# The convolution sublayer's expert combination: weighed on GpSimd, folded by three additions on VectorE

## The chip, the cores and the metric

The kernel runs on one core of a Trainium2 chip. The core has five engines with a queue of instructions each: PE (matrix products), VectorE (DVE), ScalarE (ACT), GpSimd (POOL) and SyncE (SP), which only starts transfers here. Each engine works through its queue in order; between engines only semaphores hold. The metric is the time of one execution on the device in microseconds, the median of several runs.

## The reference, cut to what matters

Twelve sublayers follow one another, each with a residual and a layer norm. The change lies in the ninth, `L2_ffn`, over 8192 tokens of width 128:

```python
x1 = x + transpose(silu(pointwise(depthwise_conv(x))))
logits = x1 @ router_w.T + router_b
top_v, top_i = lax.top_k(logits, 2)
rw = sum(one_hot(top_i, 8) * softmax(top_v)[..., None])       # 8 weights a token, 6 of them zero
ye = silu(einsum('bsd,eod->bseo', x1, expert_w) + expert_b)   # 8 experts, 128 outputs each
combined = einsum('bse,bseo->bso', rw, ye)
z = x1 + combined @ out_w.T + out_b
h = norm_w * z / sqrt(mean(z * z) + 1e-6)
y = h + gelu(h @ ff_down_w.T + ff_down_b) @ ff_up_w.T + ff_up_b
```

The line `combined` is what the change computes in another way: for every token the outputs of all eight experts are weighed and summed.

## The kernel before, in words

The tokens are cut into 16 chunks (`CHUNKS`) of 512, each of four tiles (`PER`) of 128 tokens. The sublayer is a software pipeline. Each engine has a list of stages with a lag, and `staged` runs turns i = -5, -4, ...: in turn i a stage with lag l works on chunk i - l, in the order of the list. So the list sets the order of an engine's queue, and a stage with lag 0 works in turn i on chunk i, one with lag -1 on chunk i + 1, one with lag 2 on chunk i - 2. The next sublayer (`L3_attn`) is joined to the same lists 19 turns later.

The stages that matter, with the lines of the kernel before. PE: `experts` (L3205, L3208) multiplies a tile by all eight experts in two halves of four, each half in a PSUM bank of its own, `expert_bank[0]` and `[1]`; `turn_combined` (L3220) transposes the combination; `turn_h` (L3246); `output` (L3229 to L3234) forms z; `route` (L3192) the router's logits. ScalarE: `experts_silu` (L3305) takes a half out of its bank into `expert_out`, which has room for two chunks, so that chunk c may be written when chunk c - 2 has been combined (the wait on `comb_done`); `copy_combined` (L3291); `square` (L3318), the squares of z. VectorE: `convolve` (L3061, L3064), `mix_two` (L3098 to L3112), which turns the two best experts into eight weights, `add_pointwise` (L3071), `combine` (L3126, L3128), `rank` (L3076 to L3092), `mean_square` (L3136), `residual` (L3144, L599, L603). GpSimd: `rms` (L3376, L3380), the reciprocal root of the mean square; `rows_with_residual` (L3361, L3364, L3370), three row operations on 128x512; `inverse_std` (L611, L613, L3387, L3392).

`combine` before: for each of the eight experts and each of the four tiles one VectorE instruction on 128x128, that multiplies by the token's weight and, from the second expert on, adds to the sum. The order of VectorE's turn is convolve, mix_two, add_pointwise, combine, rank, mean_square, residual; that of PE's turn begins with down_product, turn_combined, pointwise_product, route, experts (tiles 0 and 1), turn_h, output.

## Time and profile before

| What | Value |
|---|---|
| median of three runs | 3421.12 us (3420.46 to 3427.17) |
| the profiled execution, its own time | 3423.6 us |
| its span in the trace | 3421.9 us |
| granted PE clock, mean over the span | 0.904 of full |
| the sublayer's combinations, first to last start | 2408.5 to 2670.9 us of the span |
| busy over the whole span | PE 82%, VectorE 64%, ScalarE 53%, GpSimd 54% |

The shares of the whole span are means over twelve sublayers with different limits; what the change meets is read from the sublayer's own stretch. Busy times of PE count pipelined matmuls with modelled ends. The granted clock is 1.00 for 2.4 GHz and 0.50 for 1.2 GHz.

### The profile page before, as it was taken

What the parts mean: (1) busy time and instruction counts of PE and PEld (TensorE: products, weight loads), DVE (VectorE), ACT (ScalarE), POOL (GpSimd) and SP (SyncE); (2) the same over time, 40 slices, a digit from 0 to 9 for tenths busy, and PEclk for the clock granted to TensorE, in tenths of its full rate; (3) what the DMA queues carried; (4) which work ended last, traced back from release to release, by engine and by line L of the source; (5) the groups of instructions that cost most, each with busy time, mean ns of one, the idle gap of its engine ahead of it and who ended that gap; (6) DMA issues with size and microseconds to landing.
All of it is one profiled execution on the core that took longest, in us unless ns stands there. A gap on an engine that the chain in (4) does not pass through costs nothing. (4 is left out here: it accounts for less than half of the span.)

```text
span 3421.9 us, 83261 instructions
## 1 busy us (share of the span) xinstructions
PE 2788.9 (82%) x28622; PEld 1985.3 (58%) x28638; DVE 2187.4 (64%) x5986; ACT 1819.9 (53%) x3448; POOL 1835.7 (54%) x1742
## 2 busy tenths in 40 slices
PE   2999868978888799826459998996888679996993
PEld 2999746745556466514336665554444446665993
DVE  3122466577887588751458887777899777886124
ACT  0555456445555566502136665775566776662551
POOL 5742764357776555444665546664043755554626
PEclk9999989999998899955579999997999899997997
DMA  9887621101101121117411112221000011222784
GB/s 334 266 260 241 199 60 14 4 27 39 42 37 38 55 75 64 53 51 194 124 44 51 61 47 79 93 77 43 1 1 1 3 26 58 78 67 76 249 254 124
DMA packets 321561, 308.86 MB, mean 90 GB/s; under 512 B 110950, under 2 KB 244489, under 8 KB 320908
## 3 DMA queue, kind: packets, MB, share of 16 engines
q1 hardware_dynamic: 279644, 255.42, 24.3%
q0 software_dynamic: 16384, 33.59, 3.2%
q10 hardware_dynamic: 25264, 16.40, 1.6%
q8 instruction: 152, 2.49, 0.3%
q14 instruction: 117, 0.96, 0.1%
HBM read 167.28 MB, written 60.69 MB: 67 GB/s over the span
## 5 line engine op out<-in xcount | busy, mean ns | idle before, releaser
L956 DVE TENSOR_TENSOR moe_first_tile_y<-moe_first_out_ps,moe_first_expert_w 128x256 f32<-128x256 f32 x85 | 35.9, 424 | 245.4 <-PE moe_first_out_ps L1092 245.4
L1911 POOL TENSOR_TENSOR causal_k_blocks<-causal_k_T,headmask 128x1024 f32<-128x1024 f32 x64 | 121.3, 1898 | 96.0 <-PE causal_scores L1517 94.2
L1911 POOL TENSOR_TENSOR alibi_k_blocks<-alibi_k_T,headmask 128x1024 f32<-128x1024 f32 x64 | 121.2, 1896 | 91.5 <-PE alibi_scores L1517 90.1
L814 POOL DMA_INDIRECT moe_first_token_y<-slot_y,moe_first_slots x128 | 125.3, 979 | 82.3 <-DMA slot_y<-moe_first_tile_y 44.0
L1092 PEld LDWEIGHTS moe_first_out_ps<-moe_first_expert_w,moe_first_hid 128*128 128x128 f32 x1360 | 164.9, 192 | 4.3
L1092 PE MATMUL moe_first_out_ps<-moe_first_expert_w,moe_first_hid 128*128 128x128 f32 x1360 | 165.2, 275 | 0.0
L1911 POOL TENSOR_TENSOR full_k_blocks<-full_k_T,headmask 128x1024 f32<-128x1024 f32 x64 | 120.7, 1896 | 82.0 <-PE full_scores L1517 80.2
L1165 POOL DMA_INDIRECT slot_x<-x_tok,moe_first_slots x128 | 123.1, 962 | 66.3 <-issue 38.1
L3205 PE MATMUL L_ffn_experts<-weights_odd,x_T 128*128 128x512 f32 x256 | 139.7, 629 | 13.7 <-ACT L_ffn_expert_out L3305 12.6
L1911 POOL TENSOR_TENSOR keys_k_blocks<-keys_k_T,headmask 128x1024 f32<-128x1024 f32 x64 | 120.8, 1898 | 44.9 <-PE keys_scores L1517 43.8
L3128 DVE SCALAR_TENSOR_TENSOR L_ffn_combined<-L_ffn_expert_out,L_ffn_mix,L_ffn_combined 128x128 f32<-128x128 f32 x448 | 139.0, 372 | 4.0
L1911 POOL TENSOR_TENSOR diff_k_blocks<-diff_k_T,headmask 128x1024 f32<-128x1024 f32 x64 | 121.5, 1911 | 10.2 <-POOL diff_k_T L1898 5.6
L1662 ACT ACTIVATE diff_probs_T<-diff_pT 128x512 f32<-128x512 f32 x128 | 76.1, 595 | 85.3 <-PE diff_pT L1531 85.3
L1766 DVE TENSOR_REDUCE diff_maxima<-diff_scores 128x8 f32<-128x512 f32 x128 | 87.1, 680 | 47.1 <-PE diff_scores L1517 47.1
L1766 DVE TENSOR_REDUCE keys_maxima<-keys_scores 128x8 f32<-128x512 f32 x128 | 87.6, 685 | 46.0 <-PE keys_scores L1517 45.1
L1766 DVE TENSOR_REDUCE causal_maxima<-causal_scores 128x8 f32<-128x512 f32 x128 | 87.7, 685 | 42.3 <-PE causal_scores L1517 41.3
L3376 POOL TENSOR_SCALAR L_ffn_ms_eps<-L_ffn_ms 128x4 f32<-128x4 f32 x16 | 3.8, 235 | 206.7 <-DVE L_ffn_ms L3136 206.6
L1766 DVE TENSOR_REDUCE full_maxima<-full_scores 128x8 f32<-128x512 f32 x128 | 87.7, 685 | 41.5 <-PE full_scores L1517 40.4
L1766 DVE TENSOR_REDUCE alibi_maxima<-alibi_scores 128x8 f32<-128x512 f32 x128 | 87.7, 685 | 40.5 <-PE alibi_scores L1517 39.5
L956 DVE TENSOR_TENSOR moe_last_tile_y<-moe_last_out_ps,moe_last_expert_w 128x256 f32<-128x256 f32 x53 | 22.3, 422 | 140.2 <-PE moe_last_out_ps L1092 140.2
L1517 PE MATMUL diff_scores<-diff_k_blocks,diff_q_T 64*64 64x512 f32 x512 | 71.3, 626 | 47.8 <-POOL diff_k_blocks L1911 47.8
L1668 ACT ACTIVATE diff_probs<-diff_probs 128x512 f32<-128x512 f32 x128 | 80.3, 627 | 55.7 <-DVE diff_probs L1770 55.5
(634 smaller groups left out, 9063.0 us busy)
## 6 DMA issues: line engine op xcount, KB each, us to landing
moe_first_expert_w<-in_L_attn_experts SPq DMA_DIRECT2D x85, 578.0 KB
moe_last_expert_w<-in_L_ffn_experts SPq DMA_DIRECT2D x53, 578.0 KB
moe_first_tile_x<-slot_x SPq DMA_DIRECT2D x85, 128.0 KB, 5.1
slot_y<-moe_first_tile_y SPq DMA_DIRECT2D x85, 128.0 KB
slot_x<-blank ACTq DMA_DIRECT2D x2, 4992.0 KB, 41.6
L_ffn_tile_x<-slot_x SPq DMA_DIRECT2D x32, 256.0 KB
slot_y<-L_ffn_tile_y SPq DMA_DIRECT2D x32, 256.0 KB, 2.8
moe_last_tile_x<-slot_x SPq DMA_DIRECT2D x53, 128.0 KB, 3.8
```

Of the source, the lines that this page charges most:

```text
L814: pool.indirect_dma_start(y_in[:, p, k, r, :], None, slot_y[part][0:NTS[part] * SLOT_TILE, :], bass.IndirectOffsetOnAxis(slots[:, part, r, ...
L956: dve.tensor_tensor(y_out[:, q, :, :], out_bank[j % 2][:, 0:SLOT_TILE].rearrange("p (s d) -> p s d", s=SPAN), over(wall[:, j % RING, 2 * F ...
L1092: last = pe.matmul(out_bank[j % 2][:, D * s:D * s + D], hid[:, j % 3, b, TILE * s:TILE * s + TILE], wall[:, j % RING, FF + D * b:FF + D * ...
L1165: pool.indirect_dma_start(slot_x[part][:, :], bass.IndirectOffsetOnAxis(slots[:, part, r, t:t + 1], 0), net.x_tok[:, origin[part] + t, :], ...
L1517: got = pe.matmul(score_bank[t.p][g][S * b:S * b + S, :], q_T[64 * g:64 * g + 64, t.c.u % 2, seq], k_blocks[64 * g:64 * g + 64, t.p, :, S ...
L1662: act.activation(probs_T[:, t.p, 4 * g:4 * g + 4, :].rearrange("p k t -> p (k t)"), pT_bank[:, :], ACT.Copy)\
L1668: act.activation(e, e, ACT.Exp, scale=scale).then_inc(exped, 1)
L1766: dve.tensor_reduce(maxima[:, t.p, heads], src, AX_X, ALU.max).then_inc(max_done, 1)
L1911: pool.tensor_tensor(k_blocks[:, t.p, :, :], keys.to_broadcast([128, 8, TILE]), lanes.to_broadcast([128, 8, TILE]), ALU.mult).then_inc(spr ...
L3128: last = dve.scalar_tensor_tensor(combined[:, p, k, :], expert_out[:, p, k, e, :], w, combined[:, p, k, :], ALU.mult, ALU.add)
L3205: pe.matmul(expert_bank[g][:, :], net.x_T[:, TILE * t:TILE * t + TILE], experts_s[:, 4 * g:4 * g + 4, :].rearrange("p e d -> p (e d)"), st ...
L3376: pool.tensor_scalar(ms_eps[:, :], ms[:, :], 1.0 / D, 1e-6, ALU.mult, ALU.add).then_inc(ms_eps_done, 1)
```

## The change

VectorE's `combine` loses its 32 instructions. A new GpSimd stage `weigh`, first in GpSimd's turn, multiplies each tile of `expert_out` (128 x 8 experts x 128) in place by its tokens' eight weights, each spread over 128 columns: four instructions a chunk. VectorE then folds the weighed outputs with three additions over all four tiles at once: experts 0 to 3 plus 4 to 7, then two plus two, then one plus one into `combined`. The list of VectorE's stages is written in another order, with `mean_square` first and `combine` last, and PE's with `turn_combined` behind the experts' tiles 0 and 1. `mix_two` gets a wait so that the weights of a chunk are not overwritten before `weigh` has read them.

```diff
             def combine(c):
                 p = c % 2
-                dve.wait_ge(mix_done, c + 1)
-                dve.wait_ge(expert_done, 2 * PER * (c + 1))
+                got = expert_out[:, p, :, :, :]
+                dve.wait_ge(weighed, PER * (c + 1))
+                dve.tensor_tensor(got[:, :, 0:4, :], got[:, :, 0:4, :], got[:, :, 4:8, :], ALU.add).then_inc(fold_steps, 1)
+                dve.wait_ge(fold_steps, 2 * c + 1)
+                dve.tensor_tensor(got[:, :, 0:2, :], got[:, :, 0:2, :], got[:, :, 2:4, :], ALU.add).then_inc(fold_steps, 1)
+                dve.wait_ge(fold_steps, 2 * c + 2)
                 if c >= 2:
                     dve.wait_ge(combT_ready, c - 1)
-                for e in range(E):
...
+                dve.tensor_tensor(combined[:, p, :, :], got[:, :, 0, :], got[:, :, 1, :], ALU.add).then_inc(comb_done, 1)
...
-            return [(-4, lambda c: convolve(c) if c else None), (-1, mix_two), (-3, add_pointwise), (0, combine),
-                    (-2, rank), (2, mean_square), (5, residual)]
+            return [(2, mean_square), (-4, lambda c: convolve(c) if c else None), (-1, mix_two), (-3, add_pointwise),
+                    (-2, rank), (5, residual), (0, combine)]
...
-            return [(4, down_product), (1, turn_combined), (-3, pointwise_product), (-2, route),
-                    (-1, lambda c: experts(c, (0, 1))), (3, turn_h), (2, output), (-1, lambda c: experts(c, (2,))),
+            return [(4, down_product), (-3, pointwise_product), (-2, route), (-1, lambda c: experts(c, (0, 1))),
+                    (1, turn_combined), (3, turn_h), (2, output), (-1, lambda c: experts(c, (2,))),
                     (5, up_product), (7, turn_normed), (-1, lambda c: experts(c, (3,)))]
...
+            def weigh(c):
+                p = c % 2
+                pool.wait_ge(mix_done, c + 1)
+                for k in range(PER):
+                    pool.wait_ge(expert_done, 2 * (PER * c + k + 1))
+                    pool.tensor_tensor(expert_out[:, p, k, :, :], expert_out[:, p, k, :, :],
+                                       spread_last(mix[:, p, k, :], D), ALU.mult).then_inc(weighed, 1)
+
+            return [(0, weigh), (2, rms), (4, rows_with_residual), (5, inverse_std)]
```

VectorE's queue before, in the middle of the sublayer, from the end of `mix_two` over the combination to the residual. (`L_ffn_ms` is the mean square, `L_ffn_resid_sum` the residual sum.)

```order
L3112 TENSOR_SCALAR L_ffn_mix<-L_ffn_twice 128x32
L3071 TENSOR_TENSOR x_T<-L_ffn_pointwise,x_T 128x512
L3126 TENSOR_SCALAR L_ffn_combined<-L_ffn_expert_out,L_ffn_mix 128x128 x4
L3128 SCALAR_TENSOR_TENSOR L_ffn_combined<-L_ffn_expert_out,L_ffn_mix,L_ffn_combined 128x128 x28
L3076 TENSOR_TENSOR L_ffn_logits<-L_ffn_route,weights_odd 128x32
L3080 MAX L_ffn_top<-L_ffn_logits 128x8 x4
L3084 MAX_INDEX L_ffn_index<-L_ffn_top,L_ffn_logits 128x8 x4
L3088 TENSOR_TENSOR L_ffn_shifted<-L_ffn_top 128x4
L3092 CAST L_ffn_index<-L_ffn_index 128x8
L3136 TENSOR_REDUCE L_ffn_ms<-L_ffn_z_sq 128x4
L3144 TENSOR_TENSOR L_ffn_resid_sum<-L_ffn_up_ps,L_ffn_h_plus_x 128x512
```

The same place after, from the residual over the three folds into the next turn:

```order
L3140 TENSOR_TENSOR L_ffn_resid_sum<-L_ffn_up_ps,L_ffn_h_plus_x 128x512
L599 BN_STATS L_ffn_ln_stats<-L_ffn_resid_sum 128x6 x4
L603 BN_AGGR L_ffn_ln_moments<-L_ffn_ln_stats 128x2 x4
L3120 TENSOR_TENSOR L_ffn_expert_out<-L_ffn_expert_out 128x4x512
L3122 TENSOR_TENSOR L_ffn_expert_out<-L_ffn_expert_out 128x4x256
L3126 TENSOR_TENSOR L_ffn_combined<-L_ffn_expert_out 128x512
L3132 TENSOR_REDUCE L_ffn_ms<-L_ffn_z_sq 128x4
L3061 TENSOR_SCALAR L_ffn_conv<-x_T,weights_odd 128x512
L3064 SCALAR_TENSOR_TENSOR L_ffn_conv<-x_T,weights_odd,L_ffn_conv 128x8x63
```

The mean square now follows the combination at once, and the convolution and all that is behind it follow the mean square.

PE's queue before, around the turning of the combination:

```order
L3253 MATMUL L_ffn_down_ps<-L_ffn_h_T,L_ffn_down_padded 128x512
L3220 MATMUL L_ffn_turned<-ident,L_ffn_combined 128x128 x4
L3184 MATMUL L_ffn_pw<-L_ffn_conv,weights_odd 128x512
L3192 MATMUL L_ffn_route<-weights_odd,x_T 128x8 x4
L3205 MATMUL L_ffn_experts<-weights_odd,x_T 128x512
L3208 MATMUL L_ffn_experts<-L_ffn_bias_parts,L_ffn_ones_bf 128x512
```

And after, with the last of the experts' tile 1 ahead of it:

```order
L3201 MATMUL L_ffn_experts<-weights_odd,x_T 128x512
L3204 MATMUL L_ffn_experts<-L_ffn_bias_parts,L_ffn_ones_bf 128x512
L3216 MATMUL L_ffn_turned<-ident,L_ffn_combined 128x128 x4
L3242 MATMUL L_ffn_turned<-ident,L_ffn_z_normed 128x128 x4
L3225 MATMUL L_ffn_z<-ident,x_T 128x128 x4
L3227 MATMUL L_ffn_z<-L_ffn_bias_parts,L_ffn_ones_bf 128x512
L3230 MATMUL L_ffn_z<-weights_odd,L_ffn_combined_T 128x128 x4
```

The turning of the combination moved from ahead of the route and the experts' tiles 0 and 1 to right behind them; h's turning and z (`L_ffn_z`) still follow later in the same turn.

GpSimd's queue after, from the end of one turn over the next to the one behind it:

```order
L3388 TENSOR_TENSOR L_ffn_minus_mean_rstd<-L_ffn_minus_mean,L_ffn_ln_rstd 128x4
L3396 TENSOR_TENSOR L_ffn_expert_out<-L_ffn_expert_out,L_ffn_mix 128x1024 x4
L3372 TENSOR_SCALAR L_ffn_ms_eps<-L_ffn_ms 128x4
L3376 TENSOR_TENSOR L_ffn_rms_inv<-L_ffn_ms_eps,minus_half 128x4
L3357 TENSOR_TENSOR L_ffn_x_res<-x_tok,weights_odd 128x512
L3360 TENSOR_TENSOR L_ffn_h_rows<-L_ffn_z_normed,weights_odd 128x512
L3366 TENSOR_TENSOR L_ffn_h_plus_x<-L_ffn_h_rows,L_ffn_x_res 128x512
L611 TENSOR_SCALAR L_ffn_ln_var_eps<-L_ffn_ln_moments 128x4
```

The four weighings stand between the previous turn's `inverse_std` and the reciprocal root of the mean square; the rest is in its former order.

## Rows read from the trace of the kernel before

**Rows 1.** Busy microseconds by stretch; columns in the first line.

```profile
core 0: us, PE busy (x) PEld busy (x) DVE busy (x) ACT busy (x) POOL busy (x), PEclk, DMA share, GB/s
...
2580.00:2600.00 20.00, 15.67 (x70) 8.91 (x69) 19.33 (x70) 13.45 (x26) 7.68 (x10) 1.00 0.01 2
```

**Rows 2.** VectorE timeline, one turn; start, length, engine, line, operation, out<-in.

```profile
2585.59 1.87 DVE L3126 TENSOR_SCALAR L_ffn_combined<-L_ffn_expert_out,L_ffn_mix 128x128 f32<-128x128 f32 x4
2587.50 8.19 DVE L3128 SCALAR_TENSOR_TENSOR L_ffn_combined<-L_ffn_expert_out,L_ffn_mix,L_ffn_combined 128x128 f32<-128x128 f32 x28
2595.60 0.18 DVE L3076 TENSOR_TENSOR L_ffn_logits<-L_ffn_route,weights_odd 128x32 f32<-128x32 f32 x1
...
2605.30 1.87 DVE L3126 TENSOR_SCALAR L_ffn_combined<-L_ffn_expert_out,L_ffn_mix 128x128 f32<-128x128 f32 x4
```

**Rows 3.** Combination by tile: count, shortest/median/longest ns, first and last start.

```profile
L3128 DVE SCALAR_TENSOR_TENSOR L_ffn_combined<-L_ffn_expert_out,L_ffn_mix,L_ffn_combined x448: 338/347/1427, 2409.4 to 2682.7; 128x128 f32<-128x128 f32 x150
L3126 DVE TENSOR_SCALAR L_ffn_combined<-L_ffn_expert_out,L_ffn_mix x64: 253/280/1314, 2408.5 to 2670.9; 128x128 f32<-128x128 f32 x64
```

**Rows 4.** VectorE timeline, additions of two SBUF operands, before and in the stage.

```profile
2381.65 1.35 DVE L3155 TENSOR_TENSOR L_ffn_bias_low<-L_ffn_bias_rest,L_ffn_bias_middle 3x1152 f32<-3x1152 f32 x1
...
2436.66 0.68 DVE L3071 TENSOR_TENSOR x_T<-L_ffn_pointwise,x_T 128x512 f32<-128x512 f32 x1
```

**Rows 5.** GpSimd instructions by line: count, busy us, mean ns, idle before.

```profile
L1911 POOL TENSOR_TENSOR alibi_k_blocks<-alibi_k_T,headmask 128x1024 f32<-128x1024 f32 x64 | 121.2, 1896 | 91.5 <-PE alibi_scores L1517 90.1 <-ACT alibi_k_T L1641 1.4
...
L3361 POOL TENSOR_TENSOR L_ffn_x_res<-x_tok,weights_odd 128x512 f32<-128x512 f32 x16 | 20.8, 1301 | 0.0
```

**Rows 6.** Timelines of VectorE and GpSimd: alone, together, and three combinations' starts.

```profile
2582.83 1.20 DVE L3110 TENSOR_TENSOR L_ffn_twice<-L_ffn_both,L_ffn_lean 128x32 f32<-128x32 f32 x1
2584.06 1.00 DVE L3112 TENSOR_SCALAR L_ffn_mix<-L_ffn_twice 128x32 f32<-128x32 f32 x1
...
2582.70 1.28 POOL L3361 TENSOR_TENSOR L_ffn_x_res<-x_tok,weights_odd 128x512 f32<-128x512 f32 x1
...
2436.34 0.19 DVE L3110 TENSOR_TENSOR L_ffn_twice<-L_ffn_both,L_ffn_lean 128x32 f32<-128x32 f32 x1
...
2437.26 0.87 DVE L3126 TENSOR_SCALAR L_ffn_combined<-L_ffn_expert_out,L_ffn_mix 128x128 f32<-128x128 f32 x4
...
2448.44 0.54 DVE L3061 TENSOR_SCALAR L_ffn_conv<-x_T,weights_odd 128x512 f32<-128x512 f32 x1
...
2452.24 0.87 DVE L3126 TENSOR_SCALAR L_ffn_combined<-L_ffn_expert_out,L_ffn_mix 128x128 f32<-128x128 f32 x4
...
2470.08 0.87 DVE L3126 TENSOR_SCALAR L_ffn_combined<-L_ffn_expert_out,L_ffn_mix 128x128 f32<-128x128 f32 x4
```

**Rows 7.** PE and ScalarE timelines, the pieces of the chain; idle time in brackets.

```profile
2581.98 1.12 PE L3205 MATMUL L_ffn_experts<-weights_odd,x_T 128*128 128x512 f32 x2 [1.41 <-ACT L_ffn_expert_out L3305]
...
2584.24 0.60 PE L3246 MATMUL L_ffn_turned<-ident,L_ffn_z_normed 128*128 128x128 f32 x4
...
2595.74 0.66 PE L3220 MATMUL L_ffn_turned<-ident,L_ffn_combined 128*128 128x128 f32 x4 [2.87 <-DVE L_ffn_combined L3128]
...
2581.34 1.08 ACT L3305 ACTIVATE L_ffn_expert_out<-L_ffn_experts 128x512 f32<-128x512 f32 x2
...
2583.29 0.64 ACT L3291 ACTIVATE L_ffn_combined_T<-L_ffn_turned 128x512 f32<-128x512 f32 x1
...
2586.41 0.60 ACT L3318 ACTIVATE L_ffn_z_sq<-L_ffn_z 128x512 f32<-128x512 f32 x1 [0.80 <-PE L_ffn_z L3234]
```

**Rows 8.** Busy by stretch after PE gaps (columns as rows 1), and PE's timeline.

```profile
535.00:539.80 4.80, 0.00 (x0) 0.00 (x0) 4.69 (x19) 2.16 (x6) 4.00 (x5) 0.94 0.01 2
539.80:542.40 2.60, 2.52 (x6) 1.58 (x7) 0.75 (x2) 0.60 (x1) 1.41 (x3) 0.50 0.00 0
...
2683.10:2686.80 3.70, 1.11 (x4) 0.74 (x5) 3.13 (x12) 1.63 (x5) 2.30 (x4) 0.50 0.00 0
...
2689.80:2692.50 2.70, 2.70 (x20) 1.92 (x18) 1.39 (x3) 2.10 (x6) 2.62 (x3) 1.00 0.00 0
...
2683.10 1.11 PE L3220 MATMUL L_ffn_turned<-ident,L_ffn_combined 128*128 128x128 f32 x4 [5.41 <-DVE L_ffn_combined L3128]
```

More of the change, by code:

```diff
@@ L3042, in conv_moe @@
         expert_ready, expert_done = sem("experts_ready"), sem("experts_done")
-        comb_done = sem("combined")
+        weighed, fold_steps, comb_done = sem("experts_weighed"), sem("fold_steps"), sem("combined")
         combT_ready, combT_copied, z_ready, squared = sem("combT_ready"), sem("combT_copied"), sem("z_ready"), sem("squared")
@@ L3111, in mix_two @@
                 dve.wait_ge(r_steps, count.next())
+                if c >= 2:
+                    dve.wait_ge(weighed, PER * (c - 1))
                 dve.tensor_scalar(mix[:, c % 2, :, :], twice[:, :, :], 0.5, None, ALU.mult).then_inc(mix_done, 1)
@@ L3115, in combine @@
                 p = c % 2
-                dve.wait_ge(mix_done, c + 1)
-                dve.wait_ge(expert_done, 2 * PER * (c + 1))
+                got = expert_out[:, p, :, :, :]
[4 more added lines that the diff above has]
+                dve.wait_ge(fold_steps, 2 * c + 2)
                 if c >= 2:
                     dve.wait_ge(combT_ready, c - 1)
-                for e in range(E):
-                    if e:
-                        dve.wait_ge(comb_done, E * c + e)
-                    for k in range(PER):
-                        w = mix[:, p, k, e:e + 1]
-                        if e == 0:
-                            last = dve.tensor_scalar(combined[:, p, k, :], expert_out[:, p, k, e, :], w, None, ALU.mult)
-                        else:
-                            last = dve.scalar_tensor_tensor(combined[:, p, k, :], expert_out[:, p, k, e, :], w,
-                                                            combined[:, p, k, :], ALU.mult, ALU.add)
-                    last.then_inc(comb_done, 1)
+                dve.tensor_tensor(combined[:, p, :, :], got[:, :, 0, :], got[:, :, 1, :], ALU.add).then_inc(comb_done, 1)
             def mean_square(c):
@@ L3211, in turn_combined @@
             def turn_combined(c):
-                pe.wait_ge(comb_done, E * c + E)
+                pe.wait_ge(comb_done, c + 1)
                 if c >= 1:
@@ L3301, in experts_silu @@
                     if c >= 2:
-                        act.wait_ge(comb_done, E * (c - 1))
+                        act.wait_ge(comb_done, c - 1)
                     for g in range(2):
@@ L3393, in inverse_std @@
                     .then_inc(shift_done, 1)
-            return [(4, rows_with_residual), (2, rms), (5, inverse_std)]
+            def weigh(c):
[6 more added lines that the diff above has]
+            return [(0, weigh), (2, rms), (4, rows_with_residual), (5, inverse_std)]
         yield Flow(sub, tail, vector, sync, tensor, scalar, gpsimd, {
```

## The prediction

> **What bounds the kernel now.** I read the busy table by stretch first. In the convolution sublayer's steady part VectorE is busy 19.3 us of every 20, PE 15.7, ACT 13.4, GpSimd 7.7 [rows 1]: VectorE sets the pace, and GpSimd looks free. Then VectorE's timeline for one turn of the program (one chunk of 512 tokens) [rows 2]: the combination begins at 2585.59, ends as the router's addition starts at 2595.60, and the next one begins at 2605.30. So a turn is 19.71 us: 10.01 of combination and 9.70 of all else. The sixteen combinations start from 2408.5 to 2670.9 [rows 3]: six of the 15 turns between have the full 19.7, those before and after take 14.4 to 18.1, as stages join and leave.
>
> **What goes, what comes.** The four scalings and 28 multiply-adds of a chunk go (10.01 us). Three additions over 2048, 1024 and 512 elements come. Additions of two SBUF operands took 0.68 us at 512 elements and 1.35 at 1152 [rows 4], so 1.04 ns per element: an estimate of 2.28 + 1.21 + 0.68 us and two handovers of 0.04, 4.25 us. VectorE's own work falls by 5.8 us a turn.
>
> GpSimd gets four multiplications of 128x1024. The nearest row is its mask multiplication of the same size with a broadcast operand, 1.90 us [rows 5]; twice its 1.30 us for 128x512 would be 2.60. I take 1.90, since the shape is the same: 7.6 us a turn (bounds 7.6 and 10.4). On top of 7.7 busy per 20 it still fits a turn.
>
> **What VectorE does beside GpSimd.** The same small addition took 0.19 us alone (at 2436.34) and 1.20 while GpSimd's 128x512 addition ran from 2582.70 to 2583.98; the step behind it took 1.00 beside the next GpSimd instruction [rows 6]. VectorE stood until each ended. The price shows whole where GpSimd's three row additions join: combinations start at 2437.26, 2452.24 and 2470.08, so one turn took 14.98 us and the next 17.84 [rows 6], 2.85 us for those three. They stay, and will again meet VectorE's small mixing steps: after the change GpSimd's row additions follow its reciprocal root, which follows the mean square, and about 2 us later VectorE has done its convolution and starts those steps. I keep 2.85 (bounds 0, and about 6 if the weighing too falls on VectorE's working part).
>
> **The wait that the new order adds.** This decides. VectorE's turn i now begins with mean_square(i-2) and ends with combine(i). mean_square(i-2) waits for ScalarE's square(i-2) of the same turn, which waits for PE's output(i-2), which stands in PE's queue behind turn_combined(i-1), which waits for combine(i-1): the last thing that VectorE did. So VectorE must stand while this chain runs, and queued behind the waiting instruction are the convolution, the mixing, the router and the residual, none of which needs it. PE's queue lengthens it: turn_combined now comes after the experts' tiles 0 and 1 of chunk i+1. ScalarE may not write tile 0 before combine(i-1) has freed that half of expert_out, and tile 1 needs the PSUM banks that tile 0 leaves.
>
> Its steps, from [rows 7]: SiLU of the first half tile 0.60 (half of the pair's extent is overlap, each reads about 0.60); two pairs of expert matmuls, from 2581.98 to the next work at 2584.24, 2.26; turning the combination 0.66; its copy 0.64; from turning h at 2584.24 to the square's start at 2586.41, 2.17; the square 0.60. With five handovers of about 0.05 that is 7.2 us. Before, the mean square stood ten steps behind the combination and this chain ran beside VectorE's work.
>
> The weighing of chunk i lies in this stand: GpSimd's turn ended with the reciprocal root that waits for the moments just ahead of the folds, so it starts weighing about 1 us after the folds and ends about 8.5 us after them. It is hidden; without that cover it would cost up to 7.6 us.
>
> **The clock.** PE's last work that can run before combine(i) is the route and the experts' tile 0, about 3.0 us, started when the router has read its logits; from there VectorE has 1.4 us of router, 1.9 of residual and 4.25 of folds left. So PE stands about 7.6 - 3.0 + 0.7 = 5.2 us a turn. After 4.8 us without a matmul the granted clock was 0.50 (1.2 GHz) in the next 2.6 us; after 5.41 us it was 0.50 as well, the four turnings took 1.11 instead of 0.66, and 1.00 was back 6.7 us later [rows 8]. After 2.87 us the turning took 0.66 [rows 7]. So PE's part of the chain (2.26 + 0.66 + 2.17 = 5.1 us) begins at half clock: plus 5.1 if all of it does, nothing if none. I take 2.5, since the clock came back 2.6 to 6.7 us after work resumed.
>
> **The sum.** A full turn becomes 7.2 (chain) + 7.9 (9.70 without the 1.01 and 0.81 us held in it) + 4.25 (folds) + 2.85 (held) = 22.2 us at full clock, 24.7 with the clock's 2.5, against 19.7. Six full turns: +30 us. Turns 2 to 5, where the chain is there but not yet every stage: they took 14.4, 15.0, 17.8 and 17.9 and become about 16.9, 18.5, 22.6 and 24.7, +18. Turns 12 to 14, where convolution, addition and router leave in turn: 18.1, 17.2, 17.2 become 22.7, 20.7, 19.1, +10. At the start there is no chain and the folds are short: the first combination ends 3.3 us and the second another 2.4 us earlier, -6. At the end the last turn has neither mixing nor experts (-2), and the rows' root of chunk 13 is done before the last fold instead of behind it (-2). Together +48 less rounding: 47 us. From the profiled execution's 3423.6 us that is 3470.6; the median of the three runs lies 2.5 lower, so 3468.
>
> **Rivals.**
> 1. The clock stays up (the idle is broken, or comes back at once): 22.2 a turn. Six turns +15, turns 2 to 5 +11, turns 12 to 14 +2, the ends -10: +18, 3439. For it: one 2.87 us gap left the clock alone. Against: both gaps near 5 us in [rows 8] did not.
> 2. Faster: the held time goes. If GpSimd's row additions no longer meet VectorE's small steps and the clock stays up, a turn is 7.2 + 7.9 + 4.25 = 19.3, 0.4 less than before; with the ends' -10 and the ramp's +3 about -10: 3411. It decides as soon as chain and held time together are under 19.7 - 12.15 = 7.6 us. Against: the chain alone is 7.2. Were VectorE's stand not there at all, PE's 15.7 of 20 would bound, 3.5 us less a turn over 16 turns: 3365. The order speaks against it, so I give it little.
> 3. No change: the shared access alone bounds. GpSimd's 7.6 + 3 x 1.3 us and VectorE's two-operand work, 4.25 of folds and 3.80 of convolution, mixing and addition (2448.44 to 2452.24 [rows 6]), taken one after the other are 19.6 us a turn, and if everything else hides, the time stays near 3421. The Trainium skill, SBUF — State Buffer, section Who interferes with whom, says of the port pair shared by these two engines that whichever instruction takes it first has it for its whole length and the other is blocked; 0.19 against 1.20 us agrees, and by that rule alone the time would stay. I think the chain ends later than that.
> 4. Slower still: weighing at 2.60 us ends 11 us after the folds and holds the convolution, and all of the chain runs at half clock: 2.5 to 3.5 us a turn more, about 3500.
>
> **Chances.** Forecast 0.58; rival 1 0.18; rival 2 0.11 (0.03 of it the bound by PE); rival 3 0.07; rival 4 0.06. The range takes in the forecast's clock term at most of its width and rival 1 with its held time down to about 2: 3426 to 3497. A measurement here tells 0.2% (7 us) from no change. Slower by more: forecast, rivals 1 and 4, 0.82. Same: 0.08. Faster: 0.10.
>
> **What would show it.** In the profile after: VectorE idle ahead of the mean square 7 to 11 us a turn, ended by ScalarE's square; three folds of 2.3, 1.2 and 0.7 us; weighing at 1.9 us inside that idle time; the small mixing steps still taking about 1 us beside GpSimd's row additions; PE idle about 5 us ahead of the experts' tile 1, with 0.50 clock after it; turns of 24 to 25 us. It is wrong if the mean square waits under 5 us, or if the turn is below 19.7.

## The result, and the profile after

The changed kernel takes 3492.79 us (median of 8 runs, 3489.35 to 3500.01) against 3422.1 for the kernel before (8 runs, 3419.69 to 3427.17): a ratio of 1.0206, 95% interval 1.0195 to 1.0217. That is 70.7 us slower where I forecast 46 (3468); it lies inside the range, near its upper end. The profiled execution took 3492.28 us with a span of 3490.4. In it VectorE was busy 46 us less than before (2141.3 against 2187.4 us), GpSimd 164 us more (1999.8 against 1835.7), and the kernel still lost: what was taken off VectorE was not what ended last.

VectorE's timeline of one full turn after the change, which answers to [rows 2] (start, length, engine, line, operation, out<-in, then in brackets the idle time ahead and what ended it). A stand is such a stretch of idle time ahead of a waiting instruction; a step is held when it takes longer beside another engine's instruction than alone.

```profile
2615.73 0.69 DVE L3132 TENSOR_REDUCE L_ffn_ms<-L_ffn_z_sq 128x4 f32<-128x512 f32 x1 [8.80 <-ACT L_ffn_z_sq L3314]
...
2618.66 1.20 DVE L3102 TENSOR_TENSOR L_ffn_both<-L_ffn_hot 128x32 f32<-128x32 f32 x1
2619.78 1.13 DVE L3103 TENSOR_TENSOR L_ffn_apart<-L_ffn_hot 128x32 f32<-128x32 f32 x1
2620.94 1.30 DVE L3107 TENSOR_TENSOR L_ffn_lean<-L_ffn_apart,L_ffn_tilt 128x32 f32<-128x32 f32 x1
...
2624.57 0.17 DVE L3092 CAST L_ffn_index<-L_ffn_index 128x8 f32<-128x8 uint32 x1
...
2626.70 2.26 DVE L3120 TENSOR_TENSOR L_ffn_expert_out<-L_ffn_expert_out 128x2048 f32<-128x2048 f32 x1
2628.99 1.22 DVE L3122 TENSOR_TENSOR L_ffn_expert_out<-L_ffn_expert_out 128x1024 f32<-128x1024 f32 x1
2630.25 0.69 DVE L3126 TENSOR_TENSOR L_ffn_combined<-L_ffn_expert_out 128x512 f32<-128x512 f32 x1
2639.74 0.69 DVE L3132 TENSOR_REDUCE L_ffn_ms<-L_ffn_z_sq 128x4 f32<-128x512 f32 x1 [8.80 <-ACT L_ffn_z_sq L3314]
```

GpSimd's timeline beside the mixing steps and from the same folds on, which answers to [rows 5, 6]:

```profile
2618.53 1.28 POOL L3357 TENSOR_TENSOR L_ffn_x_res<-x_tok,weights_odd 128x512 f32<-128x512 f32 x1
...
2631.66 7.46 POOL L3396 TENSOR_TENSOR L_ffn_expert_out<-L_ffn_expert_out,L_ffn_mix 128x1024 f32<-128x1024 f32 x4
...
2642.54 1.29 POOL L3357 TENSOR_TENSOR L_ffn_x_res<-x_tok,weights_odd 128x512 f32<-128x512 f32 x1
```

The turn shown runs from 2606.93 (end of the third fold of the turn before, where the stand begins) to 2630.94: 24.01 us; four of the six full turns take 23.85 or 23.86. Of it 8.80 us are a stand ahead of the mean square, ended by ScalarE's square. The folds take 2.26, 1.22 and 0.69 us. The four weighings (7.46 us, 1.90 each with their overlaps) lie whole inside the next stand, from 0.7 us after the folds to 8.2 us after them. Of four mixing steps that take 0.19 us alone, three take 1.20, 1.13 and 1.30: they stand beside GpSimd's row additions (2618.53 to 2622.19). These now follow the reciprocal root. In the kernel before they stood ahead of it in GpSimd's list (`rows_with_residual`, `rms`, `inverse_std`), so the change turned these two stages round as well.

The chain inside the stand, which answers to [rows 7, 8]: PE's timeline, then ScalarE's, then busy time by stretch of this chain (columns in the first line).

```profile
2631.63 1.88 PE L3201 MATMUL L_ffn_experts<-weights_odd,x_T 128*128 128x512 f32 x2 [3.19 <-ACT L_ffn_expert_out L3301]
...
2635.57 0.60 PE L3216 MATMUL L_ffn_turned<-ident,L_ffn_combined 128*128 128x128 f32 x4
2636.91 0.63 PE L3242 MATMUL L_ffn_turned<-ident,L_ffn_z_normed 128*128 128x128 f32 x4 [0.73 <-issue]
```

```profile
2630.98 1.09 ACT L3301 ACTIVATE L_ffn_expert_out<-L_ffn_experts 128x512 f32<-128x512 f32 x2 [2.21 <-DVE L_ffn_combined L3126]
...
2636.21 0.60 ACT L3287 ACTIVATE L_ffn_combined_T<-L_ffn_turned 128x512 f32<-128x512 f32 x1 [3.12 <-PE L_ffn_turned L3216]
...
2639.12 0.60 ACT L3314 ACTIVATE L_ffn_z_sq<-L_ffn_z 128x512 f32<-128x512 f32 x1 [0.75 <-PE L_ffn_z L3230]
```

```profile
core 0: us, PE busy (x) PEld busy (x) DVE busy (x) ACT busy (x) POOL busy (x), PEclk, DMA share, GB/s
...
2631.62:2633.20 1.58, 1.57 (x2) 0.47 (x3) 0.00 (x0) 1.48 (x5) 1.58 (x2) 0.58 0.00 0
2633.20:2636.00 2.80, 2.80 (x9) 1.33 (x7) 0.00 (x0) 0.00 (x0) 2.80 (x3) 0.63 0.00 0
2636.00:2637.50 1.50, 0.77 (x8) 0.62 (x7) 0.00 (x0) 1.29 (x3) 1.50 (x2) 1.00 0.00 0
```

It reads link by link: third fold done at 2630.94; SiLU of the first half tile to 2631.57; PE's tile 1, which had waited 3.19 us for it, up to the turning at 2635.57; turning; copy at 2636.21; turning h at 2636.91 and what stands behind it up to the square at 2639.12; the square; the mean square at 2639.74. All links but one have the lengths of [rows 7]. Tile 1 takes 3.94 us instead of 2.26: the granted clock is 0.58 and 0.63 in its two stretches after PE's idle 3.19 us. In this turn tile 0, ahead of the idle time, had already run at a mean clock of 0.58. In the turn before tile 0 ran at 1.00, PE stood 4.82 us, and tile 1 took the same 3.95 us.

Where the 70.7 us lie. The sublayer's first convolution starts at 2375.84 us in this trace and at 2375.83 in the one before, so ends of combinations can be compared directly. "After, held back" is an experiment told below.

| Stretch (from one end of a combination to another) | before | after | difference | forecast | after, held back |
|---|---|---|---|---|---|
| first convolution to first combination | 41.7 | 46.5 | +4.7 | -3.3 | 39.5 |
| turn 1 | 14.4 | 13.2 | -1.2 | -2.4 | 15.9 |
| turns 2 to 5 | 65.1 | 99.8 | +34.7 | +18 | 81.2 |
| turns 6 to 11 | 118.4 | 143.6 | +25.3 | +30 | 144.8 |
| turns 12 to 14 | 52.5 | 56.1 | +3.6 | +10 | 56.2 |
| turn 15 and the rest of the span | | | +1.2 | -4 | |

So the full turns cost a little less than forecast, and the start and turns 1 to 5 together 26 us more. VectorE's timeline at the end of turn 2 and the start of turn 3, and GpSimd's beside it:

```profile
2448.34 1.83 DVE L3092 CAST L_ffn_index<-L_ffn_index 128x8 f32<-128x8 uint32 x1
2450.20 3.94 DVE L3120 TENSOR_TENSOR L_ffn_expert_out<-L_ffn_expert_out 128x2048 f32<-128x2048 f32 x1
2454.17 2.80 DVE L3122 TENSOR_TENSOR L_ffn_expert_out<-L_ffn_expert_out 128x1024 f32<-128x1024 f32 x1
...
2467.49 0.69 DVE L3132 TENSOR_REDUCE L_ffn_ms<-L_ffn_z_sq 128x4 f32<-128x512 f32 x1 [9.79 <-ACT L_ffn_z_sq L3314]
```

```profile
2446.01 9.88 POOL L3396 TENSOR_TENSOR L_ffn_expert_out<-L_ffn_expert_out,L_ffn_mix 128x1024 f32<-128x1024 f32 x4 [1.15 <-DVE L_ffn_mix L3114]
```

Here the weighing is not in the stand (which is 9.79 us and holds no weighing) but beside VectorE's work: four weighings take 9.88 us instead of 7.46, the two long folds 3.94 and 2.80 instead of 2.26 and 1.22, and the copy of the router's indices 1.83 where the full turn above has it at 0.17 (L3092). GpSimd is weighing chunk 3 while VectorE ranks chunk 4 and folds chunk 2.

### The profile page after: what moved, and what is told of

It reads as the page before. It is cut to its first block and busy times, and to the rows that moved or that the text cites. A ratio compares the mean times of both kernels' runs of the same rounds, so it can differ in the third digit from the quotient of the medians.

```text
span 3490.4 us, 82898 instructions
## 1 busy us (share of the span) xinstructions
PE 2809.1 (80%) x28622; PEld 1988.7 (57%) x28638; DVE 2141.3 (61%) x5522; ACT 1821.5 (52%) x3448; POOL 1999.8 (57%) x1806
## 5 line engine op out<-in xcount | busy, mean ns | idle before, releaser
L3201 PE MATMUL L_ffn_experts<-weights_odd,x_T 128*128 128x512 f32 x256 | 158.4, 705 | 63.4 <-ACT L_ffn_expert_out L3301 62.4
L3396 POOL TENSOR_TENSOR L_ffn_expert_out<-L_ffn_expert_out,L_ffn_mix 128x1024 f32<-128x1024 f32 x64 | 132.8, 2104 | 31.8 <-ACT L_ffn_expert_out L3301 25.2
L3301 ACT ACTIVATE L_ffn_expert_out<-L_ffn_experts 128x512 f32<-128x512 f32 x128 | 73.4, 596 | 79.2 <-DVE L_ffn_combined L3126 42.4
L1766 DVE TENSOR_REDUCE alibi_maxima<-alibi_scores 128x8 f32<-128x512 f32 x128 | 87.7, 685 | 40.5 <-PE alibi_scores L1517 39.5
L3201 PEld LDWEIGHTS L_ffn_experts<-weights_odd,x_T 128*128 128x128 f32 x256 | 50.1, 214 | 109.2 <-ACT L_ffn_expert_out L3301 77.2
```

The source lines that it names most:

```text
L1766: dve.tensor_reduce(maxima[:, t.p, heads], src, AX_X, ALU.max).then_inc(max_done, 1)
L3201: pe.matmul(expert_bank[g][:, :], net.x_T[:, TILE * t:TILE * t + TILE], experts_s[:, 4 * g:4 * g + 4, :].rearrange("p e d -> p (e d)"), st ...
L3301: act.activation(expert_out[:, c % 2, k, 4 * g:4 * g + 4, :].rearrange("p e d -> p (e d)"), expert_bank[g][:, :], ACT.Silu).then_inc(exper ...
L3396: pool.tensor_tensor(expert_out[:, p, k, :, :], expert_out[:, p, k, :, :], spread_last(mix[:, p, k, :], D), ALU.mult).then_inc(weighed, 1)
```

## Experiments

Times are medians; "turn" is the steady one, from end to end of a combination. Kernels are compared with runs of the kernel before on the same chip (3422 to 3425 us).

**1. The weighing held back.** To the changed kernel, one wait on GpSimd:

```diff
                 pool.wait_ge(mix_done, c + 1)
+                if c >= 1:
+                    pool.wait_ge(comb_done, c)
```

> The changed kernel with one wait more: GpSimd weighs chunk c only once chunk c-1 is combined. In the steady turns of the changed kernel it does so anyhow. In the first turns it runs a chunk ahead, each weighing takes up to 9.9 us instead of 7.6 and the long fold 3.9 instead of 2.3, and turns 2 to 5 take 99.8 us where I had expected 83. By the theory that this running ahead costs the difference, turns 2 to 5 fall to 84 to 92 us, the steady turns stay at 23.9, and the time is 3477 to 3487 us. By the rival that the chain through PE at half clock sets the first turns too and the weighing beside the folds is free, nothing moves by more than 3 us (3490 to 3496), or it gets slower as the weighing then ends later.

Measured: 3467.01 us (ratio to before 1.013, interval 1.0113 to 1.0146), 26 us faster than the changed kernel. The end of turn 2 and the stand behind it, in VectorE's and GpSimd's timelines:

```profile
2440.59 2.29 DVE L3120 TENSOR_TENSOR L_ffn_expert_out<-L_ffn_expert_out 128x2048 f32<-128x2048 f32 x1
...
2444.18 0.69 DVE L3126 TENSOR_TENSOR L_ffn_combined<-L_ffn_expert_out 128x512 f32<-128x512 f32 x1
2453.67 0.69 DVE L3132 TENSOR_REDUCE L_ffn_ms<-L_ffn_z_sq 128x4 f32<-128x512 f32 x1 [8.80 <-ACT L_ffn_z_sq L3314]
```

```profile
2445.00 7.46 POOL L3398 TENSOR_TENSOR L_ffn_expert_out<-L_ffn_expert_out,L_ffn_mix 128x1024 f32<-128x1024 f32 x4 [7.57 <-issue]
```

The folds are at full speed, the weighing at 7.46 us, and the stand is 8.80 us with the weighing in it, as in a full turn. Turns 2 to 5 fall to 81.2 us (forecast of the prediction: 83.1), and the first combination comes 7.0 us earlier, measured from the first convolution. The first stretches together (start, turn 1, turns 2 to 5) give back 23 us of the 26 by which they had overrun. The gain is larger than I expected from the turns alone since the start belongs to it. Of the 18.6 us in turns 2 to 5, 15.5 lie in VectorE's own steps. The other 3.1 lie in the stands (34.8 us in the changed kernel, 31.6 held back). There PE had stood 8.32 and 7.94 us ahead of tile 1 in turns 3 and 4, and 2.92 and 2.54 held back, and the mean granted clock over turn 3's stand was 0.65 against 0.81; that this made the stands longer was not tested by itself.

**2. PE kept at work.** To the changed kernel, three matmuls more that write what is written anyway:

```diff
                             pe.wait_ge(expert_done, 2 * t + g - 1)
+                        if k == 0 and g == 1:
+                            for again in range(3):
+                                pe.matmul(expert_bank[g][:, :], net.x_T[:, TILE * t:TILE * t + TILE],
+                                          experts_s[:, 4 * g:4 * g + 4, :].rearrange("p e d -> p (e d)"),
+                                          start=True, stop=True)
```

> The changed kernel with PE kept at work in its idle stretch: the first matmul of the second half of each chunk's tile 0 is issued three more times into the same PSUM bank before the one that counts, while PE would otherwise stand waiting for ScalarE. It computes the same. By my theory PE's part of the chain runs at half clock for some 3 to 5 us a turn and that costs 1 to 2.5 us of each steady turn and more in the first ones: the stand ahead of the mean square falls from 8.8 to 7.0 to 7.8 us, the clock after the stretch stays 1.0, and the time is 3455 to 3480 us. By the rival that the clock costs the chain nothing (ScalarE's steps and the handovers set it), the time stays at 3488 to 3497; and if the repeats themselves come into the chain, it is above that.

Measured: 3488.97 us (1.0195, 1.0179 to 1.021), 4 us less than the changed kernel and not clearly apart from it: the total lies in the rival's range. The turns tell more than the total, because PE's idle time fell to 2.24 us and the clock then stayed up in some turns and fell in others. VectorE's waits in two of them, and PE's tile 1 in the same two (columns as above):

```profile
2565.03 0.69 DVE L3132 TENSOR_REDUCE L_ffn_ms<-L_ffn_z_sq 128x4 f32<-128x512 f32 x1 [8.41 <-ACT L_ffn_z_sq L3319]
...
2587.35 0.69 DVE L3132 TENSOR_REDUCE L_ffn_ms<-L_ffn_z_sq 128x4 f32<-128x512 f32 x1 [7.11 <-ACT L_ffn_z_sq L3319]
```

```profile
2580.93:2583.18 2.25, 2.20 (x5) 1.01 (x7) 0.00 (x0) 1.47 (x5) 2.25 (x3) 1.00 0.04 11
2557.30:2560.20 2.90, 2.89 (x6) 1.15 (x7) 0.00 (x0) 1.48 (x5) 2.90 (x3) 0.74 0.00 0
```

With the clock at 1.00 tile 1 takes 2.25 us, the stand is 7.11 and the turn 22.35; where the clock averaged 0.74 the stand is 8.41. So the half clock costs 1.7 us of an 8.80 us stand. The changed kernel has one such turn itself, without a repeated matmul: from 2718.14 to 2725.25 the granted clock is 1.00, and the stand is again 7.11.

```profile
2725.25 0.69 DVE L3132 TENSOR_REDUCE L_ffn_ms<-L_ffn_z_sq 128x4 f32<-128x512 f32 x1 [7.11 <-ACT L_ffn_z_sq L3314]
```

Turns 6 to 11 take 136.9 us together instead of 143.6. The total shows less of it since turns 1 and 2 became slower (17.2 and 25.0 instead of 13.2 and 22.1). In turn 1 the steps of the convolution are held (2.12 and 3.03 us instead of 0.54 and 1.51). In turn 2 PE does not stand at all between the folds and the turning: the repeats lie in the chain, and the stand is 9.29 us instead of 6.48.

**3. Half of the weighing left out.** In the changed kernel (two of a chunk's four tiles stay unweighed, so a part of the computation is missing):

```diff
-                for k in range(PER):
-                    pool.wait_ge(expert_done, 2 * (PER * c + k + 1))
+                for k in (0, 2):
+                    pool.wait_ge(expert_done, 2 * (PER * c + k + 2))
...
-                                       spread_last(mix[:, p, k, :], D), ALU.mult).then_inc(weighed, 1)
+                                       spread_last(mix[:, p, k, :], D), ALU.mult).then_inc(weighed, 2)
```

> The changed kernel with half of the weighing left out: GpSimd multiplies tiles 0 and 2 of each chunk and not 1 and 3 (so part of the computation is missing), 3.8 us of work a turn in place of 7.6; every wait stays. By my theory the weighing is hidden in VectorE's stand in the steady turns, which stay within 0.3 us of 23.9, and only the first turns gain: 3470 to 3487 us. By the rival that GpSimd's work and VectorE's take turns at one access and its sum sets the turn, each turn falls by 3.8 us: 3435 to 3450 us.

Measured: 3478.95 us (1.0161, 1.0145 to 1.0176). Turns 6 to 11 take 144.1 us together, as in the changed kernel (143.6); turns 2 to 5 fall from 99.8 to 91.0. In the full turns the weighing is hidden, and in the first ones it is not.

**4. The mean square moved back.** In the changed kernel, VectorE's turn alone:

```diff
-            return [(2, mean_square), (-4, lambda c: convolve(c) if c else None), (-1, mix_two), (-3, add_pointwise),
-                    (-2, rank), (5, residual), (0, combine)]
+            return [(-4, lambda c: convolve(c) if c else None), (-1, mix_two), (-3, add_pointwise),
+                    (-2, rank), (2, mean_square), (5, residual), (0, combine)]
```

> The changed kernel with one stage of VectorE's turn moved: the mean square goes from the head of the turn back to its old place behind the router's ranking (convolution, mixing, addition, ranking, mean square, residual, combination). Weighing, folds and PE's new order stay. My theory is that the stand ahead of the mean square (8.8 us a turn in the changed kernel) is what made the kernel slower: with some 10 us of VectorE's own work between the folds and the mean square, the chain through PE and ScalarE runs beside that work, the stand is under 1 us, and a steady turn falls from 23.9 us to 17 to 19.7 (9.7 of other work, 4.25 of folds and 3 to 5.5 held by GpSimd): 3395 to 3425 us. Rival 1, GpSimd's weighing and VectorE's work can't run side by side, and the stand only hid the weighing: the wait moves to the folds or to the small steps, a turn is 21 us or more, 3440 us or above. Rival 2, the clock: PE still stands 5 us a turn and runs its chain at half clock, and the time stays within 10 us of the changed kernel's 3492.

Measured: 3442.97 us (1.0063, 1.0047 to 1.008): 50 us back, but still slower than before, and the turn is 21.11 us, as rival 1 of this run's expectation had it. VectorE's timeline and GpSimd's:

```profile
2539.61 1.92 DVE L3103 TENSOR_TENSOR L_ffn_apart<-L_ffn_hot 128x32 f32<-128x32 f32 x1
2541.56 1.82 DVE L3107 TENSOR_TENSOR L_ffn_lean<-L_ffn_apart,L_ffn_tilt 128x32 f32<-128x32 f32 x1
2543.42 1.82 DVE L3110 TENSOR_TENSOR L_ffn_twice<-L_ffn_both,L_ffn_lean 128x32 f32<-128x32 f32 x1
2545.27 1.81 DVE L3114 TENSOR_SCALAR L_ffn_mix<-L_ffn_twice 128x32 f32<-128x32 f32 x1
...
2551.69 2.97 DVE L3120 TENSOR_TENSOR L_ffn_expert_out<-L_ffn_expert_out 128x2048 f32<-128x2048 f32 x1
2554.69 2.00 DVE L3122 TENSOR_TENSOR L_ffn_expert_out<-L_ffn_expert_out 128x1024 f32<-128x1024 f32 x1
2556.72 1.63 DVE L3126 TENSOR_TENSOR L_ffn_combined<-L_ffn_expert_out 128x512 f32<-128x512 f32 x1
```

```profile
2539.59 7.46 POOL L3396 TENSOR_TENSOR L_ffn_expert_out<-L_ffn_expert_out,L_ffn_mix 128x1024 f32<-128x1024 f32 x4
...
2552.46 3.15 POOL L3360 TENSOR_TENSOR L_ffn_h_rows<-L_ffn_z_normed,weights_odd 128x512 f32<-128x512 f32 x1
```

No stand is left. But without it the weighing lies on VectorE's mixing: four steps take 1.92, 1.82, 1.82 and 1.81 us instead of 0.19, one for each weighing, and the row additions lie on the folds (2.97, 2.00 and 1.63 instead of 2.26, 1.22 and 0.69). Held time is 6.6 + 2.4 = 9.0 us; with 7.9 of other work and 4.2 of folds that makes the 21.1.

The same kernel with half of the weighing left out, by the edit of experiment 3:

> The kernel of the run e1 (mean square behind the ranking again) with half of the weighing left out, as in e7 (tiles 0 and 2 multiplied, 1 and 3 not: part of the computation is missing). In e1 no stand is left; four of VectorE's mixing steps lie beside four weighings and take 1.8 to 1.9 us each instead of 0.2. By my theory each weighing now holds VectorE for its whole length, so two weighings fewer make a full turn 3.3 to 3.8 us shorter, 17.3 to 17.8 instead of 21.1, and the time 3403 to 3420 us, where the same halving in e7 moved no full turn. By the rival that another chain sets e1's turn (ScalarE's tables, PE's clock), the turn falls by under 1 us and the time is 3435 or more.

Measured: 3405.48 us (0.9941, 0.9926 to 0.9956), turn 17.85. VectorE's mixing steps:

```profile
2543.91 1.92 DVE L3103 TENSOR_TENSOR L_ffn_apart<-L_ffn_hot 128x32 f32<-128x32 f32 x1
2545.86 1.82 DVE L3107 TENSOR_TENSOR L_ffn_lean<-L_ffn_apart,L_ffn_tilt 128x32 f32<-128x32 f32 x1
2547.72 0.19 DVE L3110 TENSOR_TENSOR L_ffn_twice<-L_ffn_both,L_ffn_lean 128x32 f32<-128x32 f32 x1
```

Two steps are held where there were four, and the turn is 3.26 us shorter for 3.7 us of weighing. The same halving cost and gave nothing in a full turn of experiment 3. So in the changed kernel the stand hid the weighing, and a kernel without the stand pays for it almost one to one.

**5. Weighing and folds alone, and the orders alone.** First the changed kernel with both old orders (VectorE: convolution, mixing, addition, combination, ranking, mean square, residual; PE: turning the combination second). GpSimd keeps its new order, with the row additions behind the reciprocal root:

> The weighing and the folds alone: the changed kernel with the old orders of VectorE (convolution, mixing, addition, combination, ranking, mean square, residual) and of PE (turning the combination second). The combination now comes 4 to 6 us after the turn's start, while the weighing starts there too and takes 7.6 to 10 us, so VectorE should wait 2 to 4 us for the last weighing, and a steady turn be 16 to 19 us: 3385 to 3425 us by the theory that the order made the loss. By the rival that the weighing's contention with VectorE made it, a turn is 22 us or more and the time 3460 or above.

Measured: 3462.45 us (1.0122, 1.0105 to 1.0139), turn 22.16. The number is the rival's (22 us or more, 3460 or above), but neither theory has the reason. The weighing, to which the rival put it down, takes 7.46 us here and lies in a stand of VectorE. VectorE and GpSimd wait for each other in turn:

```profile
2558.47 2.29 DVE L3120 TENSOR_TENSOR L_ffn_expert_out<-L_ffn_expert_out 128x2048 f32<-128x2048 f32 x1 [7.82 <-POOL L_ffn_expert_out L3396]
```

```profile
2542.85 0.19 POOL L3372 TENSOR_SCALAR L_ffn_ms_eps<-L_ffn_ms 128x4 f32<-128x4 f32 x1 [6.58 <-DVE L_ffn_ms L3132]
...
2550.97 7.46 POOL L3396 TENSOR_TENSOR L_ffn_expert_out<-L_ffn_expert_out,L_ffn_mix 128x1024 f32<-128x1024 f32 x4
```

VectorE stands 7.82 us for the last weighing, GpSimd 6.58 us for the mean square. GpSimd's queue does reciprocal roots, rows and the moments' root between the mean square and the weighing, and VectorE has only folds, ranking and the mean square itself (6.5 us) between the end of the weighing and the end of the mean square: one loop of 22.16 us, with VectorE busy 69.28 us of five turns' 110.80. The row additions (1.29, 1.28 and 1.58 us) are in this loop because GpSimd's list has them behind the root; with its old order they could lie in its 6.58 us stand. No run tested that.

Then the kernel before with both new orders and its own combination:

> The orders alone: the kernel before, with its combination of 32 operations on VectorE and nothing weighed on GpSimd, but with the new orders of VectorE (mean square first, combination last) and of PE (turning the combination behind the experts' first two tiles). By the theory that the order made the loss, VectorE stands 8 to 9 us ahead of each mean square here as well, a steady turn is 8.5 + 7.9 + 10.0 + up to 2.85 = 26 to 29 us, and the time is 3500 to 3550 us. By the rival that the loss comes from GpSimd's weighing and what it does to VectorE, this order costs little: under 3440 us.

Measured: 3549.77 us (1.0378, 1.036 to 1.0395), full turns 28.3 to 29.5. VectorE's wait:

```profile
2576.03 0.69 DVE L3136 TENSOR_REDUCE L_ffn_ms<-L_ffn_z_sq 128x4 f32<-128x512 f32 x1 [9.71 <-ACT L_ffn_z_sq L3318]
```

The orders of VectorE and PE alone cost about 128 us. With these orders in place, weighing and folds (with GpSimd's new order) give 57 back; in the old orders they cost 40.

And the changed kernel with PE's old order alone:

> The changed kernel with PE's old order (turning the combination second, ahead of the pointwise product, the route and the experts' first tiles); VectorE's new order stays. By my theory the chain is made by VectorE's order and its length by what lies between folds and square. With the turning second, the pointwise product, the route and tile 0 come into the chain ahead of ScalarE's copy, and tile 1 stays in it: 2 to 4 us more a turn, 3515 to 3545 us. By the rival that PE's order is what made the loss, undoing it gives most of it back: 3420 to 3450 us.

Measured: 3537.24 us (1.0325, 1.0309 to 1.0341). VectorE's wait in one turn:

```profile
2588.45 0.69 DVE L3132 TENSOR_REDUCE L_ffn_ms<-L_ffn_z_sq 128x4 f32<-128x512 f32 x1 [13.39 <-ACT L_ffn_z_sq L3314]
```

The stand grows to 13.4 us in this turn and to 11.2 in the next. PE's new order, which lengthens the chain by tile 1, is still the better one beside VectorE's new order: the old one puts the pointwise product, the route and tile 0 into it as well.

**6. The held time without the change.** The row additions hold VectorE in the kernel before too [rows 6]. To that kernel, one wait on GpSimd, and VectorE's ranking last:

```diff
+                pool.wait_ge(comb_done, E * min(c + 5, CHUNKS))
                 if c >= 1:
                     pool.wait_ge(hx_done, c)
                 pool.tensor_tensor(x_res[:, :, :], net.x_tok[:, chunk_tiles(c), :], over(up_b[:, :], PER), ALU.add)\
...
-                    (-2, rank), (2, mean_square), (5, residual)]
+                    (2, mean_square), (5, residual), (-2, rank)]
```

> The kernel before (its own combination on VectorE, PE's old order) with two edits: GpSimd's three row additions wait until VectorE has combined the chunk of the turn, and VectorE ranks behind mean square and residual instead of ahead of them, so that mean square, residual and moments, which read one SBUF operand and held nothing up beside GpSimd in the traces, lie beside the additions. By my theory the 2.85 us a turn that VectorE is held by those additions go, a full turn falls from 19.7 to 16.9 to 17.5 us, and the time is 3392 to 3405 us. By the rival that the held time only moves (to the ranking's small steps or to the mean square's), it stays at 3417 to 3425; above that if the additions now come too late for the residual.

Measured: 3402.44 us (0.9939, 0.9926 to 0.9953): faster than both kernels. The full turn is 17.74 us. VectorE's timeline, then GpSimd's:

```profile
2541.33 0.68 DVE L3136 TENSOR_REDUCE L_ffn_ms<-L_ffn_z_sq 128x4 f32<-128x512 f32 x1
2541.93 0.69 DVE L3144 TENSOR_TENSOR L_ffn_resid_sum<-L_ffn_up_ps,L_ffn_h_plus_x 128x512 f32<-128x512 f32 x1
...
2549.46 0.69 DVE L3071 TENSOR_TENSOR x_T<-L_ffn_pointwise,x_T 128x512 f32<-128x512 f32 x1 [0.73 <-ACT L_ffn_pointwise L3297]
```

```profile
2541.50 1.28 POOL L3362 TENSOR_TENSOR L_ffn_x_res<-x_tok,weights_odd 128x512 f32<-128x512 f32 x1 [10.16 <-DVE L_ffn_combined L3128]
...
2543.91 1.27 POOL L3371 TENSOR_TENSOR L_ffn_h_plus_x<-L_ffn_h_rows,L_ffn_x_res 128x512 f32<-128x512 f32 x1
```

Mean square and residual take 0.68 and 0.69 us beside the additions, as they do alone, and no mixing step is held. The turn is not quite 16.9 because VectorE now waits 0.73 us for the SiLU of the pointwise product. The wait alone, with the ranking in its old place:

> The kernel before with one edit: GpSimd's three row additions wait until VectorE has combined the chunk of the turn; VectorE's order stays (ranking, then mean square and residual). The additions then begin beside the ranking, whose last two steps read SBUF and write SBUF. By the theory that only such steps are held, the ranking's copy of the indices is held some 1.2 us and the convolution hardly, so a full turn is 18.2 to 18.9 us and the time 3404 to 3414 us, between the kernel before and c1. By the rival that the additions hold whatever VectorE does beside them, nothing is gained: 3417 to 3426 us.

Measured: 3402.97 us (0.9935, 0.9922 to 0.9949), not apart from the run with both edits; the full turn is 17.87 us. One step is held, the copy of the indices:

```profile
2544.32 1.02 DVE L3092 CAST L_ffn_index<-L_ffn_index 128x8 f32<-128x8 uint32 x1
```

So the wait does it, and moving the ranking adds nothing that can be measured. Two attempts at the remaining 0.73 us moved ScalarE's tilt:

```diff
-            return [(4, gelu), (-3, pointwise_silu), (-1, lambda c: experts_silu(c, (0,))), (3, normalise_z), (1, copy_combined),
+            return [(4, gelu), (-3, pointwise_silu), (-1, lambda c: experts_silu(c, (0,))), (-1, tilt_weights),
+                    (3, normalise_z), (1, copy_combined),
...
-                    (-1, lambda c: experts_silu(c, (3,))), (-2, tilt_weights)]
+                    (-1, lambda c: experts_silu(c, (3,)))]
```

> The kernel before with its row additions behind the combination and its ranking behind the residual, as in the run c1, and one edit more: ScalarE computes the tilt of a chunk behind the first experts' tile of the next turn instead of at the end of its turn, where the late ranking held up its GELU and the SiLU of the pointwise product. In c1 VectorE waited 0.7 us in the full turns and 2.7 us in turns without a convolution for that SiLU, ahead of its addition. By my theory these go: a full turn falls from 17.74 to 17.0 to 17.3 us, and the time from 3402 to 3392 to 3399 us. By the rival that PE (15.75 us busy of 17.75 in c1) or the new place of the tilt ahead of the mixing holds the turn, it stays at 3399 to 3406.

> The kernel of the run c2 with the tilt of the first four chunks back at the end of ScalarE's turn; later chunks keep it behind the first experts' tile of the next turn. In c2 a full turn took 17.08 us as meant, but the first three 19.9, 19.9 and 17.2 instead of 14.4, 14.4 and 15.0. By my theory these came from the tilt's place, so both gains join: first turns 14.4 to 15, full turns 17.1, 3391 to 3400 us. By the rival that the slow first turns would only come later (the first chunk with the new place takes 20 us), 3399 to 3410.

The first: 3415.78 us (0.9976, 0.9967 to 0.9985), slower than without it. The full turn does fall to 17.08, but turns 1 to 3 take 19.9, 19.9 and 17.2 us instead of 14.4, 14.4 and 15.0, because the tilt now stands behind a SiLU that waits for PE, and VectorE's mixing waits for the tilt:

```profile
2426.10 0.19 DVE L3107 TENSOR_TENSOR L_ffn_lean<-L_ffn_apart,L_ffn_tilt 128x32 f32<-128x32 f32 x1 [5.57 <-ACT L_ffn_tilt L3336]
```

The second (the tilt of chunks 0 to 3 in its old place): 3404.76 us (0.9941, 0.9927 to 0.9955), which is not better than without it and in its rival's range. Turn 3, where the place changes, takes 16.98 us instead of 14.98 (the rival had named 20), and turns 12 to 14 take 49.0 instead of 47.0, which together uses up the 4.0 us gained in turns 6 to 11.

## Why the prediction was right, and where it was not

*The wait decides.* Right. The mean square stands 8.80 us a full turn, ended by ScalarE's square, along the chain named. Taking the mean square from the head of the turn removes the stand (experiment 4), and the order alone makes it in the kernel before (experiment 5).

*The chain's 7.2 us and the clock's 2.5.* The pieces hold: at full clock the stand is 7.11 us (experiment 2). The clock's term was too large by 0.8: the stand at half clock is 8.80, and the granted clock was back at 1.00 by the turning, so that only tile 1 paid (3.94 instead of 2.26 us). I had PE's idle time as the cause (5.2 us forecast; 4.82 in some full turns and 3.2 in others, where tile 0 had already run slower) but let the low clock reach further down the chain than it did.

*Folds, held steps, other work.* I summed 4.25, 2.85 and 7.9 us, 15.0 together. From the mean square at 2615.73 to the third fold's end at 2630.94 it is 15.2. A full turn is 23.9 us instead of 24.7, and turns 6 to 11 cost 25.3 us instead of 30.

*"The weighing of chunk i lies in this stand: GpSimd's turn ended with the reciprocal root that waits for the moments."* **This is the step that failed**, and only for the first turns. That root belongs to the residual of five chunks earlier; in turns 0 to 4 there is none, so nothing kept GpSimd from starting on chunk i+1 as soon as VectorE had mixed it, early in turn i. The weighing then lay on ranking and folds: in turn 2 the copy of the indices, the first and the second fold took 1.66, 1.68 and 1.58 us too long, 4.9 together (and 0.5 more in the step ahead of the copy). For the case that the weighing falls on VectorE's working part I had named about 6 us a turn as the upper bound of the held time; in the sum I put nothing down for it. Holding GpSimd back to where I had placed it brings turns 2 to 5 from 99.8 to 81.2 us, against 83.1 forecast, and the whole to 3467, against 3468. That last agreement is in part luck: turns 6 to 11 and 12 to 14 had been forecast 4 and 6 us too slow, turn 1, where the held-back weighing lies on the convolution, 3.9 too fast, and the end 8 too fast.

*The start, -6.* Measured +3.5 (4.7 and -1.2): the same cause, since chunk 1 was weighed beside chunk 0's folds (3.97, 2.80 and 2.27 us, against 2.29, 1.22 and 0.69 held back). Held back, the first combination comes 2.3 us earlier than before, where I had 3.3.

*Turns 12 to 14, +10, and the end, -4.* Measured +3.6 and +1.2. The turns are 19.7, 19.5 and 17.0 us instead of 22.7, 20.7 and 19.1. The largest miss is in turn 12, in which no mixing step was held any more. The end stays open: from the last combination to the end of the span it is 736 to 747 us in the fourteen traces, whatever the kernel.

*Rivals.* In the full turns the clock does not stay up, and if it did the turn would be 22.35, where rival 1 had 22.2. Rival 2's point, that the held time can go, is true of the kernel before: there it brought 21 us (experiment 6). Rival 3, one shared access, does not set the changed kernel's turn, since halving GpSimd's weighing left it at 23.85. But it comes to the fore once the stand is gone: 21.1 us against the 19.6 I had summed. Rival 4's 3500 us is nearer to the measured 3493 than my 3468, but by accident: its conditions did not come true, as a weighing took 1.90 us and not 2.60, and in the full turns only tile 1 of the chain ran at half clock. The Trainium skill, SBUF — State Buffer, section Who interferes with whom, says that the blocked engine waits out the other's whole instruction. The four mixing steps of 1.8 to 1.9 us beside four weighings of 1.9 agree with it.

## What to carry to other kernels

Before work is moved from one engine to another, look for the wait that the new order puts at the head of an in-order queue: here two new orders, with a reduction placed ahead of work that does not need it, cost more (128 us) than weighing and folds gave back (57). When work is costed as hidden, name what holds it in its hiding place, and ask whether that exists in the first and last turns of the pipeline too. And where two engines hold each other up, first see which of the waiting engine's steps are held at all: one wait that laid GpSimd's additions beside steps that are not held made the kernel before 0.6% faster, and no run here that computes the whole was faster than those with this wait.
